# Two graph layers on one core: another order of work in layer 1's step, sum banks cleared by ScalarE, selections in fewer instructions, the three additions placed apart

## The chip, the core and the metric

One core of a Trainium2 chip runs the kernel. TensorE (PE) multiplies matrices, VectorE (DVE) and ScalarE (ACT) work element by element, GpSimd (POOL) issues the gathers by index and does one multiplication per node group, SyncE (SP) issues the other transfers. Each engine runs its own list of instructions in order; waits on semaphores are all that ties the lists together, so a wait at the head of an engine's list holds everything behind it on that engine. The metric is device time in microseconds of one execution: 1339.12 us, the median of 3 runs (1336.27 to 1339.72).

## The reference, cut to what matters

3125 nodes with 256 numbers each, 50,000 edges sorted by destination, 8 heads of 32.

```python
h = relu(layernorm(x));  x = x + segment_sum((h @ W)[src] * edge_weight, dst) + b     # layer 0
h = relu(layernorm(x))                                                               # layer 1:
q, k, v = h @ Wq + bq, h @ Wk + bk, h @ Wv + bv
logits = sum(q[dst] * k[src], per head) / sqrt(32)
m = segment_max(logits, dst)
ex = exp(logits - m[dst]);  denom = segment_sum(ex, dst)
out = segment_sum(v[src] * ex / (denom[dst] + 1e-16), dst) + (h @ Wskip + bskip)
y = layer_norm(h + out @ Wo + bo) * g1 + be1
x = x + layer_norm(y + relu(y @ W1 + b1) @ W2 + b2) * g2 + be2
```

## The kernel before, in words

**Tiling.** The sorted edges are packed into 416 tiles of 128 edges, and 16 tiles make a chunk `c`, 26 chunks in all. The nodes are 25 classes `k` of 125. A tile's edges all end in one class, and a chunk meets at most three classes.

**Layer 0** (up to about 616 us) gathers rows of `h`, sums them on TensorE, and writes three tables to memory: keys and values (`kv_tab`), queries (`q_tab`), and rows for the end of layer 1 (`ux_tab`).

**Layer 1** is the part that changes. TensorE, VectorE and ScalarE each run a loop `for c in range(-1, C + 5)` whose body is one step, written out by hand as a list of calls; each call names a piece of work and the chunk or class that it belongs to (`sums(c - 1, 0)`: tile 0 of the chunk one behind). This written order, with the semaphores, is all that sets the order of the work. For a chunk:

- GpSimd gathers 16 tiles of keys and values (L539). There are two sets of 16 buffers, so chunk `c + 2` may be gathered only when `rows(c, k)` on VectorE (L1222) has read chunk `c`. Between two gathers stands `attention` of one class (L520).
- `queries` (L1539): TensorE picks each edge's query, two tiles (a pair) at a time, 12 matrix instructions in two banks of sums used in turn. `products` (L1111) multiplies a pair by the gathered keys, `logits` (L1118) reduces it. A bank is free for the next pair but one when its product is done.
- The segment maximum: `logits_across` (L1552) turns the logits over; scans on VectorE run forward and backward along the edges and, by small matrix products `to_heads` (L1558) and `to_tiles` (L1567, L1570), across tiles. `pick_start` (L1158, L1159) selects a tile's start value, the `ends` instructions (L1135, L1174) select a tile's last value. `max_by_edge` (L1577) turns the maximum back, `minus_max` subtracts, `exps` (ScalarE) takes the exponential.
- `rows` scales the values (four tiles at a time), `edge_to_node` on ScalarE (L649, L653) builds the matrix that says which node each edge ends in, and `sums` (L1605) adds 4 tiles per group into three banks, `SUMS_B`, one for each class of the chunk.
- `adds_b` (L1235) adds the three banks to `node_sums` in SBUF once all 16 tiles are in. Then `zero_b` (L1593) clears the banks for the next chunk, and only then may its first sum start. `carry`, `factors` and `rescale` (L1244) correct a class that goes on from the chunk before for its larger maximum.
- For each finished class: `inverse_sums`, `attention`, `attention_across` (L1621), `output` (L1629), a norm, `up` (L1650) in two halves with `relus` (L721) behind each, `down` (L1664) in two halves, the second norm, the store.

Class numbers that choose an address are read from a table at run time (`class_rows`, L303), which stands in an engine's list as a load and a register instruction.

## Time and profile before

| | us |
|---|---|
| median of 3 runs | 1339.12 |
| profiled execution, device time | 1335.81 |
| its span in the trace | 1334.0 |
| PE busy | 1087.9 (82%) |
| DVE busy | 889.3 (67%) |
| POOL busy | 856.2 (64%) |
| ACT busy | 549.0 (41%) |

The busy times are those of the whole span, over parts with different limits; layer 1 is the part after about 616 us. Matrix instructions overlap, so the time that one takes from the next is the difference of two starts, not its duration. The chain that ended last is put at 29% on PE, 26% on POOL, 17% on DMA, 15% on "issue" and 9% on DVE.

### The profile page before, as it was taken

To read this page: it belongs to the slowest core of one execution; us is meant where nothing else is said; L and a number is where in the kernel's file an instruction comes from. 1 tells how busy PE (TensorE), PEld (TensorE's weight loads), DVE (VectorE), ACT (ScalarE), POOL (GpSimd) and SP (SyncE) were. 2 spreads that over 40 slices of the span, in tenths; PEclk is the share of its full clock that TensorE was granted. 3 is DMA by queue.
4 is the path that set the end of the run, shared out by engine and by line. 5 is a ranking of instruction groups with operands and counts; after the bars stand their busy time and mean duration, and the time that the engine had idled before them with its cause. 6 is when DMAs were issued, how large, how long until landed. Compare 5 with 4: busy or idle time off the path is not lost.

```text
span 1334.0 us, 22100 instructions
## 1 busy us (share of the span) xinstructions
PE 1087.9 (82%) x5442; PEld 791.0 (59%) x5442; DVE 889.3 (67%) x2353; ACT 549.0 (41%) x1500; POOL 856.2 (64%) x885
## 2 busy tenths in 40 slices
PE   0269777878878778755779999999999999999996
PEld 0156545555545445423456777777777777777875
DVE  7727454454454454335778888888888889888862
ACT  3101111111111111132646766676667667666752
POOL 2477777777777777727566666666666666666500
PEclk9998779788788887787889999999999999999999
DMA  8363464444444454438766777777777777777500
GB/s 255 112 207 116 143 189 143 142 155 141 143 155 139 146 157 135 149 118 275 222 212 210 222 220 226 222 222 217 216 218 218 220 221 218 215 228 220 173 15 20
DMA packets 104559, 239.20 MB, mean 179 GB/s; under 512 B 18159, under 2 KB 51291, under 8 KB 104442
## 3 DMA queue, kind: packets, MB, share of 16 engines
q0 software_dynamic: 53504, 164.28, 41.3%
q1 hardware_dynamic: 50938, 73.51, 17.3%
q8 instruction: 55, 0.90, 0.3%
q14 instruction: 62, 0.51, 0.1%
HBM read 212.81 MB, written 24.92 MB: 178 GB/s over the span
## 4 chain that ended last, share of the span: by engine, by line
PE 29%; POOL 26%; DMA 17%; issue 15%; DVE 9%; ACT 1%; DVEq 1%; POOLq 0%; SPq 0%; ACTq 0%
POOL gather_region L539 21%; PE ps L1398 13%; DMA gather_region<-h_tab,src_e 11%; DMA gather_region<-kv_tab,src_e 4%; POOL gather_region L511 3%; PE ps L1426 3%; PE ps L1433 3%; PE ps L1605 2%; POOL slot_region L520 2%; PE ps L1664 2%; DVE wide_region L1111 1%; PE ps L1539 1%; DVE node_sums L1235 1%; PE ps L1650 1%; DMA final_region<-q_tab 1%
## 5 line engine op out<-in xcount | busy, mean ns | idle before, releaser
L539 POOL DMA_INDIRECT gather_region<-kv_tab,src_e x416 | 415.6, 999 | 240.4 <-issue 115.4
L511 POOL DMA_INDIRECT gather_region<-h_tab,src_e x416 | 397.7, 956 | 144.5 <-issue 91.1
L1398 PE MATMUL ps<-gather_region,wide_region 128*128 128x256 f32 x832 | 268.9, 472 | 96.5 <-DMA gather_region<-h_tab,src_e 92.5
L1398 PEld LDWEIGHTS ps<-gather_region,wide_region 128*128 128x128 f32 x832 | 187.1, 238 | 170.2 <-issue 142.6
L1605 PE MATMUL ps<-wide_region,slot_region 128*128 128x264 f32 x832 | 262.5, 415 | 6.8 <-issue 5.4
L1539 PE MATMUL ps<-final_region,slot_region 128*128 x1248 | 185.9, 284 | 48.7 <-DMA final_region<-q_tab 26.0
L1111 DVE TENSOR_TENSOR wide_region<-gather_region,ps 128x512 f32<-128x512 f32 x208 | 141.9, 682 | 79.2 <-DMA gather_region<-kv_tab,src_e 44.8
L1539 PEld LDWEIGHTS ps<-final_region,slot_region 128*128 128x128 bf16 x1248 | 123.2, 100 | 109.6 <-issue 69.2
L1605 PEld LDWEIGHTS ps<-wide_region,slot_region 128*128 128x128 f32 x832 | 136.6, 193 | 26.1 <-issue 12.4
L1118 DVE TENSOR_REDUCE logits<-wide_region 128x16 f32<-128x512 f32 x208 | 140.0, 674 | 0.2
L649 ACT ACTIVATE wide_region<-iota_j,loc_e 128x128 f32<-128x128 f32 x416 | 131.9, 393 | 0.1
L1222 DVE TENSOR_TENSOR wide_region<-gather_region,exps 128x1024 f32<-128x1024 f32 x104 | 126.2, 1214 | 0.2 <-ACT exps L681 0.2
L936 DVE TENSOR_SCALAR wide_region<-iota_j,loc_e,w_e 128x128 f32<-128x128 f32 x416 | 111.8, 360 | 0.1
L640 ACT ACTIVATE slot_region<-slot_region 128x512 bf16<-128x512 f32 x104 | 65.5, 630 | 86.7 <-PE ps L1539 84.4
L1650 PE MATMUL ps<-slot_region,w_up 128*128 128x128 f32 x800 | 98.3, 276 | 3.1 <-DVE slot_region L1298 1.8
L973 DVE TENSOR_TENSOR slot_region<-ps,wide_region 128x512 f32<-128x512 f32 x25 | 17.3, 691 | 124.1 <-PE ps L1426 124.1
L1650 PEld LDWEIGHTS ps<-slot_region,w_up 128*128 128x128 f32 x800 | 95.2, 192 | 5.5 <-ACT slot_region L713 2.0
L1664 PE MATMUL ps<-w_down,slot_region 128*128 128x256 f32 x400 | 94.2, 379 | 0.0
L1664 PEld LDWEIGHTS ps<-w_down,slot_region 128*128 128x128 f32 x400 | 74.1, 190 | 9.3
L945 DVE TENSOR_TENSOR gather_region<-ps,gather_region 128x256 f32 x78 | 32.9, 422 | 65.6 <-PE ps L1398 56.9
L636 ACT ACTIVATE slot_region<-final_region,minus_p 128x512 f32<-128x512 bf16 x104 | 74.4, 715 | 3.1 <-issue 2.2
L653 ACT ACTIVATE slot_region<-wide_region 128x512 f32<-128x512 f32 x104 | 65.5, 630 | 5.6 <-PE ps L1605 2.4
(294 smaller groups left out, 1214.8 us busy)
## 6 DMA issues: line engine op xcount, KB each, us to landing
final_region<-q_tab SPq DMA_DIRECT2D x78, 187.5 KB
final_region<-loc_lin SPq DMA_DIRECT2D x26, 512.0 KB, 6.8
gather_region<-h_tab,src_e POOLq DMA_INDIRECT x416, 3.7
gather_region<-kv_tab,src_e POOLq DMA_INDIRECT x416, 4.5
kv_tab<-slot_region SPq DMA_DIRECT2D x25, 250.0 KB
ux_tab<-slot_region SPq DMA_DIRECT2D x25, 250.0 KB
slot_region<-ux_tab SPq DMA_DIRECT2D x25, 250.0 KB
q_tab<-slot_region SPq DMA_DIRECT2D x25, 187.5 KB
```

The costliest lines, as they stand in the source:

```text
L511: pool.indirect_dma_start(G0[:, par * CT + j, :], None, h0_tab, bass.IndirectOffsetOnAxis(src_e[:, t:t + 1], 0)).then_inc(landed[(par * CT ...
L539: pool.indirect_dma_start(KV[:, par * CT + j, :], None, kv_tab, bass.IndirectOffsetOnAxis(src_e[:, t:t + 1], 0)).then_inc(landed[(par * CT ...
L649: last = A_(AB[:, t, :], iota_j[:, :], ACT.Abs, bias=loc_e[:, e:e + 1], scale=-1.0)
L936: last = V.tensor_scalar(A0[:, c % 2, 4 * g + t, :], iota_j[:, :], loc_e[:, e:e + 1], w_e[:, e:e + 1], ALU.is_equal, ALU.mult)
L1111: V.tensor_tensor(PR[:, u % 2], KV[:, par * CT + 2 * u:par * CT + 2 * u + 2, 0:D], bank(u % 2).rearrange("p (t d) -> p t d", d=D), ALU.mul ...
L1118: V.tensor_reduce(L[:, c % 2, 2 * u:2 * u + 2, :], PR[:, u % 2].rearrange("p t (h d) -> p t h d", d=HD), AX.X, ALU.add).then_inc(S["logit_ ...
L1222: V.tensor_tensor(R[:, k, :, :, 0:HD], KV[:, j:j + 4, D:2 * D].rearrange("p t (h d) -> p t h d", d=HD), EX[:, c % 2, 4 * k:4 * k + 4, :].u ...
L1398: mm(one(sums_a(par), r[t]), A0[:, par, j, :], G0[:, par * CT + j, :], start=False, stop=True, skip_group_check=True).then_inc(S["l0_mm"], 1)
L1539: last = mm(bank(u % 2)[:, t * D:(t + 1) * D], OT[:, k % 2, e, :], rows[:, x * D:(x + 1) * D], start=(x == 0), stop=(x == 2))
L1605: mm(one(SUMS_B[:, :, 0:AW], sum_role[t]), A1[:, k % 2, t, :], R[:, k, t].rearrange("p h d -> p (h d)"), start=False, stop=True, skip_grou ...
L1650: last = mm(bank(7)[:, m % 4 * P:(m % 4 + 1) * P], W1[:, b, m * P:(m + 1) * P], N1T[:, b * P:(b + 1) * P], start=(b == 0), stop=(b == 1))
L1664: last = mm(bank(7)[:, 0:D], F1[:, m, :], W2[:, m, :], start=False, stop=(m == FK - 1), skip_group_check=True)
```

## The change

1. `zero_b` leaves TensorE. ScalarE clears the three banks with one instruction over 3 x 264 columns (a copy scaled by 0); a new semaphore `z_ready` tells TensorE's `sums(c, 0)`. Only chunk 0 is still cleared by TensorE.
2. `adds_b` becomes `add_b(c, r)`, three calls at two places. The class numbers of VectorE are read once a step (`late_classes`) in place of three times.
3. `pick_start` is one instruction with an accumulated output in place of two. The two `ends` selections and `c_sel` are `tensor_tensor` with a broadcast column in place of `tensor_scalar`.
4. On GpSimd `attention` stands behind the step's second gather in place of its fourth.
5. TensorE waits for one semaphore over four weight transfers in place of three, at the same place.
6. The lists of calls of TensorE, VectorE and ScalarE in layer 1's step are written in another order.

```diff
-            q(W0, w_view(a["L0_gnn_W"])).then_inc(S["w0_in"], 16)
+            q(W0, w_view(a["L0_gnn_W"])).then_inc(S["weights_in"], 16)
...
-                        if j == 3 and 0 <= c - 4 < NC:
+                        if j == 1:
                             attention(c - 4)
...
+            def zero_b(c):
+                if not 1 <= c < C:
+                    return
+                act.wait_ge(S["ag_added"], 3 * c)
+                A_(SUMS_B[:, :, 0:AW], ones[:, 0:1].unsqueeze(2).to_broadcast([P, 3, AW]), ACT.Copy, scale=0.0
+                   ).then_inc(S["z_ready"], 1)
...
-                V.tensor_scalar(ends[:, 0, :], sel_t[:, :], F1s[:, P - 1:P], None, ALU.mult).then_inc(S["ends_ready"], 1)
+                V.tensor_tensor(ends[:, 0, :], sel_t[:, :], F1s[:, P - 1:P].to_broadcast([P, CT]), ALU.mult).then_inc(S["ends_ready"], 1)
...
-                link(V.tensor_tensor(pick[:, k, :], bank(2)[:, at_:at_ + CT], sel_t[:, :], ALU.mult))
-                link(V.tensor_reduce(start[:, k:k + 1], pick[:, k, :], AX.X, ALU.add))
+                link(V.scalar_tensor_tensor(pick[:, k, :], bank(2)[:, at_:at_ + CT], 1.0, sel_t[:, :], ALU.mult, ALU.mult,
+                                            accum_out=start[:, k:k + 1]))
...
-                V.tensor_scalar(c_sel[:, c % 2, :], iota_j[0:H, :], LOCP[:, c:c + 1], None, ALU.is_equal
+                V.tensor_tensor(c_sel[:, c % 2, :], iota_j[0:H, :], LOCP[:, c:c + 1].to_broadcast([H, P]), ALU.is_equal
...
-            def adds_b(c):
...
+            def late_classes(c):
+                if not 0 <= c < C:
+                    return
+                dve.load(late_regs[0:3], CUVW[0:1, c, 0:3])
+                late[0:3] = [dve.snap(r, min_val=0, max_val=NC - 1) for r in late_regs[0:3]]
+                if c > 0:
+                    dve.load(late_regs[3:4], CUVW[0:1, c - 1, 0:1])
+                    late[3] = dve.snap(late_regs[3], min_val=0, max_val=NC - 1)
+
+            def add_b(c, r):
+                if not 0 <= c < C:
+                    return
+                if r == 0:
+                    dve.wait_ge(S["ag_done"], CT * (c + 1))
+                    ge(dve, S["scaled"], c + 1)
+                ge(dve, S["ag_added"], 3 * c + r)
+                s_ = one(ACCB, late[r])
+                V.tensor_tensor(s_, SUMS_B[:, r, 0:AW], s_, ALU.add).then_inc(S["ag_added"], 1)
...
-            def zero_b(c):
...
+                    if k == 0:
+                        ge(pe, S["z_ready"], c)
+                        if c == 0:
+                            for r in range(3):
+                                mm(SUMS_B[:, r, 0:AW], zb[:, 0:P], zb[:, 0:AW], start=True, stop=True,
+                                   skip_group_check=True)
...
-                adds_b(c - 2)
+                add_b(c - 2, 0)
+                add_b(c - 2, 1)
```

**TensorE, from the second half of `up` to the first sums of the next chunk, before.** L1650 is `up`, L1593 the clearing, L1552 `logits_across`, L1612 and L1613 the load of the tiles' class places, L1605 a sum.

```order
L1650 MATMUL ps<-slot_region,w_up 128x128 x8
L1593 MATMUL ps<-zeros_b 128x264 x3
L1552 MATMUL ps<-ident,logits 128x128
L1612 TENSOR_LOAD role_row
L1613 ISA
L1605 ISA
L1605 MATMUL ps<-wide_region,slot_region 128x264
```

**The same place in the change.** L1607 is `carry`, L1672 `up`, L1643 `attention_across`, L1574 `logits_across`, L1627 a sum.

```order
L1607 MATMUL ps<-c_diag,c_sel 128x8
L1672 MATMUL ps<-slot_region,w_up 128x128 x8
L1643 MATMUL ps<-ident,slot_region 128x128 x2
L1574 MATMUL ps<-ident,logits 128x128
L1634 TENSOR_LOAD role_row
L1635 ISA
L1627 ISA
L1627 MATMUL ps<-wide_region,slot_region 128x264
L1627 ISA
L1627 MATMUL ps<-wide_region,slot_region 128x264
```

The three clearing instructions are gone, `attention_across` stands ahead of the first sum, and the sums come four in a row. In a step before, the 16 sums stand in 13 separate groups with other work between; in the change in 5 (tiles 0 to 3, 4, 5 to 8, 9 to 11, 12 to 15).

**VectorE, from the first `rows` of a step, before.** L1222 is `rows`, L1118 `logits`, L1205 a small part of the carry, L1111 `products`, L303 the load of class numbers, L1235 an addition.

```order
L1222 TENSOR_TENSOR wide_region<-gather_region,exps 128x32x32
L1118 TENSOR_REDUCE logits<-wide_region 128x16
L1205 SCALAR_TENSOR_TENSOR c_diag<-ident,c_s 8x8
L1111 TENSOR_TENSOR wide_region<-gather_region,ps 128x512
L303 TENSOR_LOAD class_rows
L304 ISA
L1235 ISA
L1235 TENSOR_TENSOR node_sums<-ps,node_sums 128x264
L1235 ISA
L1235 TENSOR_TENSOR node_sums<-ps,node_sums 128x264
L1235 ISA
L1235 TENSOR_TENSOR node_sums<-ps,node_sums 128x264
```

**The same place in the change.** L1233 is `rows`, L1129 `logits`, L1258 an addition, L1122 `products`, L1216 the part of the carry, L1275 and L1277 `inverse_sums`.

```order
L1233 TENSOR_TENSOR wide_region<-gather_region,exps 128x32x32
L1129 TENSOR_REDUCE logits<-wide_region 128x16
L1258 ISA
L1258 TENSOR_TENSOR node_sums<-ps,node_sums 128x264 x2
L1122 TENSOR_TENSOR wide_region<-gather_region,ps 128x512 x2
L1258 ISA
L1258 TENSOR_TENSOR node_sums<-ps,node_sums 128x264
L1216 SCALAR_TENSOR_TENSOR c_diag<-ident,c_s 8x8
L1275 ISA
L1275 TENSOR_SCALAR rde<-node_sums 128x8
L1277 RECIPROCAL rd<-rde 128x8
L1129 TENSOR_REDUCE logits<-wide_region 128x16 x2
```

Two additions follow the first `rows` almost at once, two products stand ahead of the third, and no class numbers are loaded in between. From the end of this `rows` to the start of `products(c + 1, 1)` VectorE's list held 18 instructions before (loads not counted) and holds 28 in the change.

**ScalarE, behind the first matrix of `edge_to_node`, in the change.** L651 and L655 are `edge_to_node`, L669 `carry_exp`, L731 the first half of `relus`, L683 the clearing, L676 `factors`.

```order
L651 ACTIVATE wide_region<-iota_j,loc_e 128x128 x4
L655 ACTIVATE slot_region<-wide_region 128x512
L669 ACTIVATE c_s<-c_d 8x1
L731 ACTIVATE slot_region<-ps,b_new 128x128 x4
L683 ACTIVATE ps<-ones 128x3x264
L676 ACTIVATE fac<-ps 128x8
L651 ACTIVATE wide_region<-iota_j,loc_e 128x128 x4
```

The clearing is new in this list; it stands behind the first half of `relus` and ahead of `factors`.

## Rows read from the trace of the kernel before

**Rows 1.** Windows: length, busy us of PE, PEld, DVE, ACT, POOL, clock, DMA, GB/s

```profile
616.00:701.00 85.00, 63.58 (x318) 39.90 (x317) 69.14 (x151) 42.03 (x104) 54.35 (x55) 0.86 0.74 230
701.00:1277.00 576.00, 553.48 (x3395) 429.81 (x3396) 496.36 (x1184) 384.15 (x1096) 374.67 (x366) 0.99 0.70 213
1277.00:1334.00 57.00, 45.59 (x263) 38.01 (x261) 22.65 (x57) 23.48 (x78) 2.01 (x2) 0.99 0.06 19
```

**Rows 2.** Timeline: start, duration, first and last forward scan of the full steps

```profile
701.34 0.48 DVE L1166 TENSOR_TENSOR_SCAN f2s<-breaks,start,ps 128x128 f32<-128x128 f32 x1
...
1276.98 0.48 DVE L1166 TENSOR_TENSOR_SCAN f2s<-breaks,start,ps 128x128 f32<-128x128 f32 x1
```

**Rows 3.** Groups by line, 701 to 1277 us: busy, mean ns | idle before, releasers

```profile
L539 POOL DMA_INDIRECT gather_region<-kv_tab,src_e x344 | 344.9, 1003 | 183.0 <-issue 95.1 <-DVE wide_region L1222 87.4
...
L1539 PE MATMUL ps<-final_region,slot_region 128*128 x1038 | 148.6, 276 | 14.0 <-DVE wide_region L1111 11.9 <-ACT slot_region L640 0.9 <-issue 0.9
L1111 DVE TENSOR_TENSOR wide_region<-gather_region,ps 128x512 f32<-128x512 f32 x174 | 118.8, 683 | 47.0 <-DMA gather_region<-kv_tab,src_e 38.0 <-PE ps L1539 8.6 <-issue 0.3
L1118 DVE TENSOR_REDUCE logits<-wide_region 128x16 f32<-128x512 f32 x175 | 117.9, 674 | 0.0
...
L1222 DVE TENSOR_TENSOR wide_region<-gather_region,exps 128x1024 f32<-128x1024 f32 x88 | 106.4, 1209 | 0.0
...
L1235 DVE TENSOR_TENSOR node_sums<-ps,node_sums 128x264 f32 x66 | 28.5, 432 | 17.8 <-issue 11.5
```

**Rows 4.** Timeline of PE in one step: start, duration, [idle before]

```profile
1059.61 0.51 PE L1593 MATMUL ps<-zeros_b 1*128 1x264 bf16 x3
...
1060.89 0.71 PE L1605 MATMUL ps<-wide_region,slot_region 128*128 128x264 f32 x2 [0.43 <-ACT slot_region L653]
...
1067.99 0.91 PE L1539 MATMUL ps<-final_region,slot_region 128*128 x6 [1.35 <-DVE wide_region L1111]
...
1081.10 1.50 PE L1605 MATMUL ps<-wide_region,slot_region 128*128 128x264 f32 x6
1082.44 0.82 PE L1539 MATMUL ps<-final_region,slot_region 128*128 x6
1083.09 0.61 PE L1605 MATMUL ps<-wide_region,slot_region 128*128 128x264 f32 x2
1083.63 0.38 PE L1585 MATMUL ps<-c_diag,c_sel 8*128 8x8 f32 x2
```

**Rows 5.** Timeline of DVE in the same step

```profile
1061.90 0.23 DVE L1135 TENSOR_SCALAR ends<-sel_t,f1s 128x16 f32<-128x16 f32 x1
...
1066.89 0.69 DVE L1111 TENSOR_TENSOR wide_region<-gather_region,ps 128x512 f32<-128x512 f32 x1 [2.23 <-DMA gather_region<-kv_tab,src_e]
...
1076.29 0.17 DVE L1158 TENSOR_TENSOR pick<-ps,sel_t 128x16 f32<-128x16 f32 x1
1076.49 0.17 DVE L1159 TENSOR_REDUCE start<-pick 128x1 f32<-128x16 f32 x1
...
1080.92 1.21 DVE L1222 TENSOR_TENSOR wide_region<-gather_region,exps 128x1024 f32<-128x1024 f32 x1
```

**Rows 6.** Timeline of ACT in the same step

```profile
1060.26 0.63 ACT L653 ACTIVATE slot_region<-wide_region 128x512 f32<-128x512 f32 x1
1062.96 0.38 ACT L688 ACTIVATE slot_region<-ps 128x256 f32<-128x256 f32 x1 [2.07 <-PE ps L1621]
...
1081.30 1.14 ACT L721 ACTIVATE slot_region<-ps,b_new 128x128 f32<-128x128 f32 x4
```

**Rows 7.** Timeline of POOL in the same step

```profile
1059.26 0.94 POOL L539 DMA_INDIRECT gather_region<-kv_tab,src_e  x1 [0.30 <-issue]
1060.61 1.40 POOL L520 TENSOR_TENSOR slot_region<-node_sums,rd 128x256 f32<-128x256 f32 x1 [0.41 <-DVE rd L1256]
...
1082.40 0.94 POOL L539 DMA_INDIRECT gather_region<-kv_tab,src_e  x1 [4.17 <-DVE wide_region L1222]
```

**Rows 8.** The gathers' time from issue to landing, 701 to 1277 us

```profile
DMA to landing us min/median/max: 3.4/4.4/7.6
```

More of the change, by code:

```diff
@@ L1173, in backward_ends @@
                 link(scan(B1s[:, :], BRK[:, c % 2, 1:P + 1], F2s[:, :], -BIG, True))
-                V.tensor_scalar(ends[:, 1, :], sel_t[:, :], B1s[:, 0:1], None, ALU.mult).then_inc(S["ends_ready"], 1)
+                V.tensor_tensor(ends[:, 1, :], sel_t[:, :], B1s[:, 0:1].to_broadcast([P, CT]), ALU.mult).then_inc(S["ends_ready"], 1)
             def backward_carry(c):
@@ L1586, in carry @@
                    ).then_inc(S["cs_done"], 1)
-            def zero_b(c):
-                if not 0 <= c < C:
-                    return
-                ge(pe, S["ag_added"], 3 * c)
-                for r in range(3):
-                    mm(SUMS_B[:, r, 0:AW], zb[:, 0:P], zb[:, 0:AW], start=True, stop=True, skip_group_check=True)
             def sums(c, j):
@@ L1700, in _ @@
                 logits_across(c)
                 sums(c - 1, 0)
+                sums(c - 1, 1)
+                sums(c - 1, 2)
+                sums(c - 1, 3)
+                to_heads(c, 0)
                 queries(c + 1, 1)
-                sums(c - 1, 1)
-                attention_across(c - 3)
-                to_heads(c, 0)
-                sums(c - 1, 2)
-                queries(c + 1, 2)
-                output(c - 3)
+                sums(c - 1, 4)
+                output(c - 3)
+                to_tiles(c, 0)
@@ new lines, in _ @@
+                down(c - 4, 0)
+                to_heads(c, 1)
+                sums(c - 1, 5)
+                sums(c - 1, 6)
+                sums(c - 1, 7)
+                sums(c - 1, 8)
+                to_tiles(c, 1)
+                queries(c + 1, 2)
+                queries(c + 1, 3)
+                down(c - 4, 1)
+                max_by_edge(c)
+                queries(c + 1, 4)
+                queries(c + 1, 5)
+                sums(c - 1, 9)
+                sums(c - 1, 10)
+                sums(c - 1, 11)
@@ L1712 @@
+                norm_across(c - 3)
+                sums(c - 1, 12)
+                sums(c - 1, 13)
+                sums(c - 1, 14)
+                sums(c - 1, 15)
+                queries(c + 1, 6)
+                up(c - 3, 0)
 def kernel(**inputs):
```

122 lines of the change are left out of this document (46 added, 76 removed).

## The prediction, made before the changed kernel was run

> **What bounds the kernel now.** I read the page's 40 slices first, then windows, then in the full steps the groups by line, the waits and one step of each engine's timeline. Layer 0 (to 616 us) is left alone: edit 5 merges waits that stood one behind the other. The full steps of layer 1 run from the scan at 701.34 to the one at 1276.98 [rows 2]: 22 steps in 575.6 us, **26.2 us a step**. In that window PE is busy 553.5 of 576 us, 25.2 us a step, and idle 1.0; DVE is busy 22.6 and ACT 17.5; the clock is 0.99 of full, the upper of its two levels (2.4 GHz) [rows 1]. So TensorE is the bound there, and the reader is to see two things behind its figure.
>
> First, its idle time comes from elsewhere. The largest group is `queries` waiting for VectorE's `products`, 11.9 us, and `products` itself waited 38.0 us for gathered rows, 1.7 us a step [rows 3]. In the step shown `products(c + 1, 1)` waited 2.23 us for a gather and PE then 1.35 us for that product [rows 4, 5]. Gathers land 3.4 to 7.6 us after issue, 4.4 in the middle [rows 8].
>
> Second, "busy" is not all work. Three sums in a row (x6, since each is two matrix instructions) take 1082.44 - 1081.10 = 1.34 us, 0.45 each; one sum alone takes 1083.63 - 1083.09 = 0.54 [rows 4]. A sum that stands alone between other work costs some 0.1 us more.
>
> GpSimd isn't the bound: a gather comes every 0.94 + 0.30 us, and it idles 87.4 us in the window for `rows` to free buffers [rows 3, 7].
>
> **The change part by part**, per step, against 26.2 us.
>
> *Clearing off TensorE.* Three instructions in 0.51 us go [rows 4]: **-0.5**. ScalarE gets one instruction of 792 columns. The trace has none of this size: 256 columns take 0.38 us and 512 take 0.63 [rows 6], 0.25 per 256, so my estimate is 0.38 + 536 x 0.25/256 = 0.90 us. From below it can't be under the 0.63 of 512 columns; from above, three such pieces would be 3 x 0.38 = 1.15, and with a slow write to three banks perhaps twice that, 2.3. I take 0.9. ScalarE has 26.2 - 17.5 = 8.7 us free, so its busy time costs nothing; what counts is whether it is done in time. The chain is now: last sum of a chunk, two additions (1.0 us, from a mean of 432 ns [rows 3] and a wait between them), two products (1.2), third addition (0.4), clearing (0.9), 3.7 us with handovers. ScalarE's list has the first half of `relus` ahead of it, which waits for `up`'s first half (about 2.4 us behind the last sum) and takes 1.14 us [rows 6]: clearing then ends at about 4.8. Meanwhile TensorE has a query pair (0.65 us, from 1082.44 to 1083.09 [rows 4]), `up` (1.8), two query pairs (1.3), `carry` (0.3), `up` (1.8), `attention_across` and `logits_across` (0.7): 6.5 us. The clearing is hidden with 1.7 us to spare; that is its price if the cover goes: every us beyond it costs one per step.
>
> *Sums in groups.* 13 groups become 5. At most 8 x 0.1 = 0.8 goes, at least 0 if the surcharge belongs to the neighbour (it also occurs behind a small matrix with a wait). I take **-0.5**.
>
> *VectorE's instructions.* Two instructions of 0.17, started 0.20 apart, become one with an accumulated output, twice a step [rows 5]; an estimate of 0.25 each saves 0.3. The `ends` selections take 0.23 as `tensor_scalar` where a `tensor_tensor` of the same 16 columns takes 0.17 [rows 5], saving 0.1 for both. `c_sel` I leave at zero between -0.1 and +0.1. The loads of class numbers ahead of the additions cost 11.5 us "issue" in the window, 0.5 a step [rows 3]; the new load stands just ahead of `forward`, which has to wait for `to_tiles` anyway, so I take 0.3 of it as saved (0 to 0.5). Together VectorE gets about 0.7 us shorter, which brings its work and small gaps to some 23.2 us. That is worth nothing by itself while TensorE is the bound; it is cover.
>
> Against the `ends` and `c_sel` edits speaks a rule. The trace has `tensor_scalar` at 0.23 us, slower than `tensor_tensor` at 0.17. The Trainium skill (VectorE: DVE Perf Modes, "The perf-mode tier table") says that an fp32 `tensor_scalar` from SBUF runs at 2x and `tensor_tensor` at 1x. By the rule the three swaps would add an estimated 8 + 8 + 67 ns, 2 us over all steps, where the rows make them save 2; for 16 columns the trace disagrees with the rule, for `c_sel`'s 128 it has no row.
>
> *The gather's margin.* This is the largest term. I count VectorE's list from the end of the first `rows` to the start of `products(c + 1, 1)`, with 0.60 for a product or reduce (683 and 674 ns less the overlap of two neighbours), 1.13 for `rows` [rows 3], 0.45 for a scan, 0.18 for a small one. Before: 4 products and reduces, 3 additions, 2 `rows`, 1 scan, 8 small and the 0.5 of loads: 2.4 + 1.5 + 2.3 + 0.45 + 1.45 + 0.5 = 8.6, with PE's wait of 0.4 about 9.0 us. The fourth gather, which that product needs, starts at 1082.40 + 3 x 1.25 = 1086.15, 4.0 us behind the end of `rows` [rows 5, 7]. Margin 5.0 us: inside 3.4 to 7.6, hence waits up to 2.2. After: 8 products and reduces, 3 additions, 3 `rows`, 3 scans, `rescale`, 10 small: 4.8 + 1.4 + 3.4 + 1.35 + 0.35 + 1.8 = 13.1 us. GpSimd issues two gathers (to 2.8 us), then `attention` waits for `inverse_sums`, which VectorE ends at 0.6 + 1.0 + 1.2 + 0.4 + 0.55 = 3.75; with its 1.40 us [rows 7] the third gather starts at 5.45, the fourth at 6.7. Margin 6.4 us, 1.4 more; for the pair before it the margin is likewise some 6. Waits of 1.06 us in the mean (38.0 over 36) then nearly vanish. The wait of 1.0 us that GpSimd gets ahead of `attention` costs nothing: 16 gathers at 1.25, some long ones (1 us more), `attention` with handovers 1.6 and this wait make 23.7.
>
> Through it PE's 1.0 us of idle time falls. At best by 1.0, at least by 0; I take **-0.5**, since each bunch of queries is now tied more tightly to VectorE, whose 23.2 us leave it little slack.
>
> *Sum.* 26.2 - 0.5 - 0.5 - 0.5 = 24.7; walking through one step of both lists with these pitches I find no wait of TensorE over 0.4 us, and get 23.8 to 24.2. I take **24.6 us**. 22 steps x 1.6 = 35 us. The three lighter steps at the start of layer 1 (PE busy only 63.6 of 85 us [rows 1]) lose some of their waits for additions and gathers: 3. The end (57 us, a chain through single classes [rows 1]) keeps its order of dependences: 0 to 1. In all 39: 1335.8 - 39 = 1297 us for the profiled execution. The median of the runs is 3.3 above that execution, so **1300 us**.
>
> **Rivals.**
> - *VectorE becomes the bound.* For: 23.2 us of work in 24.6, and faster steps want more of the DMA engines (0.70 x 26.2/24.6 = 0.75), so landings lengthen. Against: the margins above. With 1.0 of gather waits and 1.2 of waits for TensorE left it is 25.4 us a step: 22 x 0.8 + 3 = 21 saved, 1318.
> - *Full effect.* All idle time and all surcharges go: 26.2 - 0.5 - 0.8 - 1.0 = 23.9, 22 x 2.3 + 4 = 55 saved, 1284. Against: six queries' handovers a step must all fit.
> - *No change.* The busy time of PE doesn't shrink (the surcharge is not in the groups) and new waits eat the 0.5 of clearing: 26.1, 1337.
> - *ScalarE's clearing becomes the wait; slower.* It has one place: TensorE's first sum of a chunk. It needs 6.5 us; the chain is 4.8. It decides from 1.7 us more on, and the kernel is slower than before once it ends over 1.7 + 1.6 = 3.3 us late, as when VectorE comes to its additions 3 us behind the last sum because `exps`, in ScalarE's list behind two norms, holds the first `rows`. With 4.5 us late the step is 27.4: 22 x 1.2 = 26 more, 1365. Against it: 8.7 us of free time on ScalarE.
>
> **How the numbers follow.** Forecast (24.2 to 25.0 a step, 1291 to 1309) 0.50; VectorE bound 0.23; full effect 0.14; no change 0.06; clearing late 0.07. A measurement of this kernel tells 0.3% (4 us) from no change. Faster takes the first three cases with a little of the others' edges, 0.87; same 0.05; slower 0.08. The range leaves out the two last cases and the tail of full effect: 1282 to 1325.
>
> **What would show it.** Right: steps of 24 to 25 us between forward scans; PE busy over 96% of the window; gather waits of `products` under 0.5 us a step; no wait of a sum for ScalarE's clearing, which takes about 0.9 us; single-instruction picks near 0.25. Wrong: sums that wait for the clearing; `queries` that wait for `products` over 1 us a step; gathers of a step that start late because `attention` waits long; a step still at 26 with fewer sum groups, which would say that the surcharge was never the groups'.

## The result, and the profile after

The changed kernel takes **1331.15 us** (median; 1323.46 to 1337.52) against 1339.24 us for the kernel before (1335.66 to 1345.61; 15 executions of each): a ratio of 0.9941, 95% interval 0.9918 to 0.9963. It is faster, by 8 us and not by 39; 1300 us was wrong, and the time lies above the range of 1282 to 1325.

The profiled execution has a span of 1329.4 us. First two of the windows of [rows 1] again, with the same columns:

```profile
616.00:701.00 85.00, 62.87 (x306) 41.90 (x306) 68.67 (x152) 43.20 (x105) 56.28 (x55) 0.80 0.74 230
701.00:1277.00 576.00, 538.97 (x3364) 438.70 (x3362) 498.82 (x1194) 401.91 (x1127) 367.50 (x367) 0.99 0.71 214
```

And the first and last forward scan of the full steps, as in [rows 2]:

```profile
702.79 0.48 DVE L1177 TENSOR_TENSOR_SCAN f2s<-breaks,start,ps 128x128 f32<-128x128 f32 x1
...
1273.54 0.48 DVE L1177 TENSOR_TENSOR_SCAN f2s<-breaks,start,ps 128x128 f32<-128x128 f32 x1 [0.24 <-DVE pick L1169]
```

A step takes 570.75 / 22 = **25.9 us** (before 26.2, forecast 24.6). PE's busy share of the window is 538.97 / 576 = 0.936, so 24.3 us a step (before 25.2) and 1.7 idle (before 1.0). Its work did get shorter; more than half of that turned into new idle time. So the new idle time is what has to be explained, not the busy time.

The waits of the same window name it (engine, line, what was waited for: total us, times, longest):

```profile
DVE wide_region L1122 <- DMA gather_region<-kv_tab,src_e: 31.2, 20, 2.8
...
PE ps L1580 <- DVE ends L1146: 16.4, 17, 2.2
...
PE ps L1627 <- DVE wide_region L1233: 6.5, 12, 0.6
...
PE ps L1561 <- issue: 5.6, 21, 0.3
PE ps L1627 <- issue: 4.2, 8, 0.7
```

The wait for gathers hardly fell: 31.2 us against 38.0 [rows 3]. But it now comes in 20 waits where before it came in 36. Sorted by pair, all but the last stand ahead of `products(c + 1, 0)`, the step's first pair, one in nearly every step; before, 11 stood there and 17 ahead of `products(c + 1, 1)` (701 to 1240 us). TensorE has a wait that it did not have: `to_heads` (L1580) for the end values of the forward scan, 16.4 us; the four rows of PE above hold 32.7 of its 37.0 us of idle time. And no row says that a sum waited for ScalarE's clearing.

One step of PE, in the place of [rows 4]:

```profile
1034.93 0.27 PE L1574 MATMUL ps<-ident,logits 128*128 128x128 f32 x1
1035.04 1.95 PE L1627 MATMUL ps<-wide_region,slot_region 128*128 128x264 f32 x8
1038.81 0.21 PE L1580 MATMUL ps<-ends,sel_h 128*8 128x16 f32 x2 [1.83 <-DVE ends L1146]
1039.06 0.93 PE L1561 MATMUL ps<-final_region,slot_region 128*128 x6
1040.49 0.71 PE L1627 MATMUL ps<-wide_region,slot_region 128*128 128x264 f32 x2 [0.51 <-issue]
```

The same step of VectorE, in the place of [rows 5]:

```profile
1033.85 1.22 DVE L1233 TENSOR_TENSOR wide_region<-gather_region,exps 128x1024 f32<-128x1024 f32 x1
1037.53 0.69 DVE L1122 TENSOR_TENSOR wide_region<-gather_region,ps 128x512 f32<-128x512 f32 x1 [2.47 <-DMA gather_region<-kv_tab,src_e]
1038.14 0.41 DVE L1135 TENSOR_TENSOR_SCAN f1s<-breaks,ps 128x128 f32<-128x128 f32 x1
1038.58 0.17 DVE L1146 TENSOR_TENSOR ends<-sel_t,f1s 128x16 f32<-128x16 f32 x1
...
1042.42 0.17 DVE L1169 SCALAR_TENSOR_TENSOR pick<-ps,sel_t 128x16 f32<-128x16 f32 x1 [0.59 <-PE ps L1589]
1042.52 0.08 DVE L1169 DVE_READ_ACCUMULATOR pick<-ps,sel_t 128x1 f32 x1
...
1062.91 0.69 DVE L1122 TENSOR_TENSOR wide_region<-gather_region,ps 128x512 f32<-128x512 f32 x1 [1.05 <-DMA gather_region<-kv_tab,src_e]
```

VectorE stands 2.47 us at 1037.53 in front of `products(c + 1, 0)`, for a gather. Behind it in its queue is `forward_ends(c)` (scan, then `ends`), whose input has lain ready since TensorE's turning of the logits at 1035.2. TensorE gets through its sums, then stands 1.83 us for `ends`, and 0.51 us more at the next bunch of sums.

Why the gather is late, from GpSimd and SyncE one step on (in the place of [rows 7]; the bracket is the idle time before; SPq is SyncE's queue):

```profile
1054.83 0.94 POOL L541 DMA_INDIRECT gather_region<-kv_tab,src_e  x1 [3.42 <-DVE wide_region L1233]
1056.08 0.95 POOL L541 DMA_INDIRECT gather_region<-kv_tab,src_e  x1 [0.31 <-issue]
1058.44 0.61 POOL L522 TENSOR_TENSOR slot_region<-node_sums,rd 128x256 f32<-128x256 f32 x1 [1.42 <-DVE rd L1277]
1059.20 0.98 POOL L541 DMA_INDIRECT gather_region<-kv_tab,src_e  x1
```

```profile
1053.60 0.33 SPq L443 DMA_DIRECT2D out_x<-slot_region  x1
1054.87 0.30 SPq L438 DMA_DIRECT2D slot_region<-ux_tab  x1
1055.22 0.36 SPq L401 DMA_DIRECT2D final_region<-loc_lin  x1
```

The product that waits at 1062.91 needs the second gather, issued at 1056.08: 6.8 us earlier. VectorE would have come to it at 1061.86, so the margin (from the issue of a pair's second gather to VectorE being free for its product) is 5.8 us. Just around these issues SyncE starts the store of the output, the load of `ux` (250 KB) and the load of places (512 KB). The page has their sizes (issues, KB each, us to landing):

```profile
final_region<-loc_lin SPq DMA_DIRECT2D x26, 512.0 KB, 7.4
...
slot_region<-ux_tab SPq DMA_DIRECT2D x25, 250.0 KB
```

In the kernel before, the same loads went out ahead of the step's first gather, which started at 1082.40 [rows 7]:

```profile
1080.51 0.30 SPq L438 DMA_DIRECT2D slot_region<-ux_tab  x1
1080.86 0.36 SPq L401 DMA_DIRECT2D final_region<-loc_lin  x1
```

```profile
1083.65 0.95 POOL L539 DMA_INDIRECT gather_region<-kv_tab,src_e  x1 [0.30 <-issue]
```

```profile
1089.72 0.69 DVE L1111 TENSOR_TENSOR wide_region<-gather_region,ps 128x512 f32<-128x512 f32 x1 [1.08 <-DMA gather_region<-kv_tab,src_e]
```

So the new order of work moved the two against each other: the load of places was issued 1.5 us ahead of the first gather, and is now issued 0.4 us behind it (medians of the steps: 1.8 ahead, 0.3 behind).

Over all gathers from 701 to 1240 us, in the place of [rows 8] (the kernel before has a median of 4.5 in this window):

```profile
DMA to landing us min/median/max: 3.4/5.1/8.6
```

The groups of the edited lines, in the place of [rows 3] (busy us, mean ns | idle before):

```profile
L683 ACT ACTIVATE ps<-ones 128x792 f32<-128x792 f32 x22 | 18.7, 852 | 0.0
L522 POOL TENSOR_TENSOR slot_region<-node_sums,rd 128x256 f32<-128x256 f32 x22 | 13.5, 615 | 33.9 <-DVE rd L1277 33.9
...
L1209 DVE TENSOR_TENSOR c_sel<-iota_j,loc_first 8x128 f32<-8x128 f32 x22 | 6.0, 275 | 0.0
...
L1146 DVE TENSOR_TENSOR ends<-sel_t,f1s 128x16 f32<-128x16 f32 x22 | 3.9, 176 | 0.8
```

### The profile page after: what moved, and what is told of

The parts are those of the page before. It is cut to its first block and busy times, and to the rows that moved or that the text cites. A ratio compares the mean times of both kernels' runs of the same rounds, so it can differ in the third digit from the quotient of the medians.

```text
span 1329.4 us, 21921 instructions
## 1 busy us (share of the span) xinstructions
PE 1062.1 (80%) x5367; PEld 796.4 (60%) x5367; DVE 886.4 (67%) x2353; ACT 566.4 (43%) x1525; POOL 849.3 (64%) x885
## 5 line engine op out<-in xcount | busy, mean ns | idle before, releaser
L541 POOL DMA_INDIRECT gather_region<-kv_tab,src_e x416 | 426.7, 1026 | 218.6 <-issue 105.8
L1422 PE MATMUL ps<-gather_region,wide_region 128*128 128x256 f32 x832 | 265.5, 468 | 100.5 <-DMA gather_region<-h_tab,src_e 93.6
L1627 PE MATMUL ps<-wide_region,slot_region 128*128 128x264 f32 x832 | 218.7, 403 | 11.8 <-DVE wide_region L1233 6.5
L1561 PE MATMUL ps<-final_region,slot_region 128*128 x1248 | 176.6, 284 | 43.5 <-DMA final_region<-q_tab 28.3
L1122 DVE TENSOR_TENSOR wide_region<-gather_region,ps 128x512 f32<-128x512 f32 x208 | 138.9, 682 | 61.4 <-DMA gather_region<-kv_tab,src_e 34.1
L1627 PEld LDWEIGHTS ps<-wide_region,slot_region 128*128 128x128 f32 x832 | 152.4, 195 | 38.8 <-issue 17.2
L1129 DVE TENSOR_REDUCE logits<-wide_region 128x16 f32<-128x512 f32 x208 | 134.5, 666 | 0.9
L651 ACT ACTIVATE wide_region<-iota_j,loc_e 128x128 f32<-128x128 f32 x416 | 132.0, 390 | 0.0
L1233 DVE TENSOR_TENSOR wide_region<-gather_region,exps 128x1024 f32<-128x1024 f32 x104 | 126.5, 1218 | 0.0
L1672 PE MATMUL ps<-slot_region,w_up 128*128 128x128 f32 x800 | 100.0, 279 | 5.7 <-ACT slot_region L731 3.9
L1672 PEld LDWEIGHTS ps<-slot_region,w_up 128*128 128x128 f32 x800 | 93.3, 192 | 7.1 <-issue 4.4
L655 ACT ACTIVATE slot_region<-wide_region 128x512 f32<-128x512 f32 x104 | 65.6, 631 | 69.0 <-PE ps L1627 66.5
L731 ACT ACTIVATE slot_region<-ps,b_new 128x128 f32<-128x128 f32 x200 | 57.0, 371 | 50.5 <-PE ps L1672 50.5
```

Of the source, the lines that this page charges most:

```text
L541: pool.indirect_dma_start(KV[:, par * CT + j, :], None, kv_tab, bass.IndirectOffsetOnAxis(src_e[:, t:t + 1], 0)).then_inc(landed[(par * CT ...
L651: last = A_(AB[:, t, :], iota_j[:, :], ACT.Abs, bias=loc_e[:, e:e + 1], scale=-1.0)
L1122: V.tensor_tensor(PR[:, u % 2], KV[:, par * CT + 2 * u:par * CT + 2 * u + 2, 0:D], bank(u % 2).rearrange("p (t d) -> p t d", d=D), ALU.mul ...
L1129: V.tensor_reduce(L[:, c % 2, 2 * u:2 * u + 2, :], PR[:, u % 2].rearrange("p t (h d) -> p t h d", d=HD), AX.X, ALU.add).then_inc(S["logit_ ...
L1233: V.tensor_tensor(R[:, k, :, :, 0:HD], KV[:, j:j + 4, D:2 * D].rearrange("p t (h d) -> p t h d", d=HD), EX[:, c % 2, 4 * k:4 * k + 4, :].u ...
L1422: mm(one(sums_a(par), r[t]), A0[:, par, j, :], G0[:, par * CT + j, :], start=False, stop=True, skip_group_check=True).then_inc(S["l0_mm"], 1)
```

## The experiments

The theory: `products(c + 1, 0)` stands in front of the scan in VectorE's queue and waits for a gather that SyncE's transfers delay. The rivals: the waits come from the DMA engines being full, wherever the product stands; the loss is elsewhere (`attention` ahead of two gathers, ScalarE's clearing, the new instruction forms). All runs had five rounds; medians, and ratios to the kernel before, whose own medians beside them were 1339.19 to 1340.28 us. "Step" is between the 4th and the 26th forward scan, over 22.

**Where the product stands.** In the changed kernel, one line moved.

```diff
+                forward_ends(c)
                 products(c + 1, 0)
-                forward_ends(c)
```

> The changed kernel with one line moved: products(c+1, 0) stands behind forward_ends(c) on VectorE, no longer ahead of it. Theory A (the product waits for the step's first pair of gathers and holds the forward scan, so TensorE's to_heads waits 0.8 us a step and loses 0.5 us more at the load behind it): to_heads then waits for nothing, the gather wait itself falls only by the 0.6 us of the scan, from 1.4 to about 0.8 us a step; 0.8 to 1.3 us a step less on TensorE, 1305 to 1316 us. Theory B (TensorE is paced by its own list, the wait at to_heads only moves elsewhere): within 0.3% of the changed kernel, 1327 to 1335 us.

Measured: 1305.57 us, ratio 0.9745 (0.9714 to 0.9776), step 24.85. The wait for gathers stayed; what stands behind it changed:

```profile
DVE wide_region L1122 <- DMA gather_region<-kv_tab,src_e: 24.9, 20, 3.1
...
PE ps L1589 <- DVE sv L1165: 10.7, 12, 1.3
```

`to_heads` no longer waits for the forward scan, and 26 us come back with the gathers as late as before. What remains is that the next link, `forward_carry` (`sv`), still stands behind the product. So it goes behind that too:

```diff
-                products(c + 1, 0)
                 forward_ends(c)
                 rows(c - 1, 2)
                 forward_carry(c)
                 forward_starts(c)
+                products(c + 1, 0)
```

> The changed kernel with products(c+1, 0) on VectorE moved further back, behind forward_starts(c), so that to_tiles(c, 0) on TensorE no longer stands behind it either. In a1 (product behind forward_ends, 1305.6 us) VectorE still waited 25 us for gathers in 549 us and TensorE 10.7 us for forward_starts. Theory A (the wait for the step's first gathers costs what stands behind it on VectorE and is waited for by TensorE): both waits fall, the gather wait by the 1.7 us that the product is later; another 0.5 us a step, 1292 to 1300 us. Theory B (what is left in a1 is TensorE's own work and the product is now late for query pair 2): no better than a1, 1303 to 1312 us.

Measured: **1288.24 us, ratio 0.9616 (0.9579 to 0.9653)**, step 24.0: the fastest of all, 4 us below the range expected, and better than both kernels. Its windows and waits from 701 to 1240 us:

```profile
701.00:1240.00 539.00, 529.47 (x3393) 437.45 (x3392) 504.29 (x1209) 406.58 (x1140) 355.58 (x366) 1.00 0.75 229
```

```profile
PE ps L1561 <- issue: 6.4, 21, 0.6
...
DVE wide_region L1122 <- DMA gather_region<-kv_tab,src_e: 2.2, 5, 0.7
```

PE is busy 98% of it. Over all gathers the landings hardly changed (median 4.8 us against 5.1), and the step's second gather took 7.8 us in the median against 7.1:

```profile
DMA to landing us min/median/max: 3.4/4.8/8.7
```

In the step shown below the second gather is issued at 1003.44 and its product starts at 1012.13. The margin is 8.7 us instead of 5.8 and covers the slowest landing, 8.7 us.

```profile
1003.44 0.95 POOL L541 DMA_INDIRECT gather_region<-kv_tab,src_e  x1 [0.30 <-issue]
```

```profile
1012.13 0.67 DVE L1122 TENSOR_TENSOR wide_region<-gather_region,ps 128x512 f32<-128x512 f32 x1
```

The counter-test puts the changed kernel's order of these two into the kernel before, alone:

```diff
-                forward_ends(c)
                 products(c + 1, 0)
+                forward_ends(c)
```

> The kernel before with products(c+1, 0) on VectorE ahead of forward_ends(c), as in the changed kernel, instead of behind it; nothing else. Theory A (that place is what cost the change its gain): the gather wait that the kernel before has at products(c+1, 0) or (c+1, 1) comes to stand ahead of the scan and TensorE's to_heads waits for it: slower than the kernel before by 8 to 25 us, 1348 to 1365 us. Rival (the place costs only in the changed order, where TensorE comes to to_heads with little behind it): within 0.3%, 1335 to 1344 us.

Measured: 1350.36 us, ratio 1.0091 (1.0063 to 1.0119), step 26.45, with the same wait of TensorE as the changed kernel:

```profile
PE ps L1558 <- DVE ends L1135: 18.3, 19, 3.7
```

So this swap costs 11 us by itself in the kernel before and 26 us in the changed one. The waits of TensorE account for the 11: the new wait for `ends` is 18.3 us, while its waits for `products` fell from 11.9 us to 4.6. Why the swap costs twice as much in the changed kernel was not tried apart; the wait for `ends` is not longer there (16.4 us).

**Why the gather is late.** The load of places cut to one partition from chunk 2 on. The kernel leaves out nearly all the bytes of this load, and TensorE picks the queries by stale places; its instructions stay the same:

```diff
-                    q(LB[:, par, :], loc_lin[c * CE:(c + 1) * CE].partition_broadcast(P)).then_inc(lb_in[par], 16)
+                    rows_ = P if c < 2 else 1
+                    q(LB[0:rows_, par, :], loc_lin[c * CE:(c + 1) * CE].partition_broadcast(rows_)).then_inc(lb_in[par], 16)
```

> The changed kernel in which the load of the edges' places (512 KB, a broadcast to 128 partitions) is cut to one partition from chunk 2 on; so the queries of those chunks are picked with stale places. Theory A (SyncE's three transfers, 887 KB, are issued within 2 us of the step's first two gathers and make them land late, 6.8 to 8 us behind their issue): the wait of the first product for gathers falls from 1.4 to under 0.4 us a step, and the time to 1300 to 1312 us. Theory B (the first gathers land late for a reason of their own, such as the start after GpSimd's pause): the wait stays at 1.2 or more and the time above 1325 us.

Measured: 1301.04 us, ratio 0.9705 (0.9677 to 0.9732), step 24.55, in the changed order otherwise. From 701 to 1240 us the waits for gathers fall from 28.8 us to 6.2, and the median landing from 5.1 to 4.5 us:

```profile
DVE wide_region L1123 <- DMA gather_region<-kv_tab,src_e: 6.2, 8, 1.3
```

The bytes of SyncE's transfer delay the gathers. Issuing it behind the three queries instead, with all its bytes:

```diff
                 if c < C:
-                    load_tiles(c)
                     load_queries(c)
+                    load_tiles(c)
                     load_breaks(c)
```

> The changed kernel with one line moved on SyncE: the 512 KB load of the edges' places stands behind the three query loads, which start some 4 us later, and no longer within a microsecond of the step's first gather. Theory A (those 512 KB make the first pair of gathers land late): the wait of products(c+1, 0) for gathers falls from 1.4 to under 0.6 us a step, 1302 to 1315 us. Rival (any transfer in the step's traffic delays the gathers alike, so the loads only trade places and the next pairs are late): 1325 us or more.

Measured: 1305.99 us, ratio 0.975 (0.9712 to 0.9789), step 24.66, wait for gathers 13.0 us. Both moves at once (the product behind the starts, the places behind the queries):

> Both moves of b1 and a5 together on the changed kernel. Theory A: each removes the same wait, so together they give hardly more than the better of them: 1290 to 1300 us, gather waits under 5 us in 549 us. Rival (two separate costs): the two gains add, under 1285 us.

Measured: 1296.28 us, ratio 0.9669 (0.9631 to 0.9707), step 24.19: 8 us *slower* than the product's move alone, with waits for gathers of 11.2 us where under 5 were expected:

```profile
DVE wide_region L1122 <- DMA gather_region<-kv_tab,src_e: 11.2, 19, 1.4
```

Sorted by their place in the step, the gathers show what the two moves did (medians of the steps from 701 to 1240 us, in us from issue to landing; a minus sign puts the load ahead; the last column has VectorE's largest waits for gathers, by pair):

| | load of places behind gather 1 | gather 1 | gather 2 | gather 3 | gather 4 | largest waits |
|---|---|---|---|---|---|---|
| kernel before | -1.8 | 4.5 | 5.5 | 4.9 | 6.7 | pair 1: 12.4, pair 2: 18.9 |
| changed kernel | 0.3 | 6.0 | 7.1 | 4.8 | 6.5 | pair 1: 28.8 |
| nearly no bytes of places | 0.3 | 5.0 | 5.8 | 5.2 | 7.0 | pair 1: 6.2 |
| places behind the queries | 5.8 | 5.0 | 5.7 | 6.7 | 7.7 | pair 1: 6.7, pair 4: 5.5 |
| product behind the starts | 0.3 | 5.8 | 7.8 | 4.7 | 6.4 | pair 4: 2.0 |
| both moves | 5.7 | 4.9 | 5.4 | 6.7 | 7.6 | pair 2: 2.9, pair 4: 8.1 |

Both ways of keeping the 512 KB off the first two gathers bring the second one from 7.1 us back to 5.7 or 5.8, near the 5.5 of the kernel before. With its bytes kept, the load delays gathers 3 and 4 instead. Once the step's first pair has its margin, the early place is the better one, and the move only hands the delay to later pairs. The two cures are rivals, not a sum. Nor are the DMA engines simply full: in the fastest kernel their share is 0.75, higher than in the changed one (0.73 from 701 to 1240 us), and hardly any wait is left. What the load of `ux` and the store beside it add was not tried apart.

**The other suspects.** The clearing back on TensorE (three instructions a chunk, as before), in the changed kernel:

```diff
-                zero_b(c - 1)
...
-                        ge(pe, S["z_ready"], c)
-                        if c == 0:
+                        ge(pe, S["ag_added"], 3 * c)
+                        if True:
```

> The changed kernel with the three clearing matrix instructions back on TensorE, just ahead of the first sum of each chunk, and none on ScalarE. If TensorE's busy time is the bound (the prediction): 0.5 us a step more, some 12 us, 1342 to 1345 us. If TensorE's waits for VectorE swallow it (Theory A: a step is set by the chain from the gathers through the product and the scan to to_heads, which has the wait behind the clearing): the 0.5 us go into the wait at to_heads, within 0.3%, 1327 to 1335 us.

Measured: 1329.35 us, ratio 0.9929 (0.9902 to 0.9956), step 25.72. The 0.5 us that it adds to TensorE cost nothing: the wait for `ends` takes it up.

```profile
PE ps L1579 <- DVE ends L1145: 6.7, 10, 1.2
```

The same edit, with `products(c + 1, 0)` behind `forward_starts(c)` as in the fastest kernel:

> b1 (products(c+1, 0) behind forward_starts, 1288.2 us, steps of 24.0 us, TensorE busy 98% of the full steps) with the clearing of the sum banks back on TensorE. Theory (TensorE's own work is the bound once it waits for nothing; in a3, with waits, the same edit cost nothing): the clearing now costs its 0.3 to 0.5 us in each of 25 steps, 1296 to 1301 us. Rival (ScalarE's clearing never helped; other engines set 24.0 us): 1286 to 1292 us.

Measured: 1304.93 us, ratio 0.9733 (0.9708 to 0.9757), step 24.60. Here it costs 0.6 us a step, 16.7 us in all, more than the 8 to 13 that I expected. Counted from start to start, the three clearing instructions take 0.44 us of a step and their neighbours 0.14 us more. The mirror image, clearing on ScalarE in the kernel before (its waits for weights are merged into one there too, all ahead of layer 0):

```diff
+                zero_b(c - 1)
...
-                ge(pe, S["ag_added"], 3 * c)
-                for r in range(3):
+                ge(pe, S["z_ready"], c)
+                for r in range(3 if c == 0 else 0):
```

> The kernel before with only the clearing moved to ScalarE (ahead of factors), and one semaphore for the weights. Here the three additions stand right ahead of TensorE's clearing and logits_across, and TensorE still waits for products and gathers. Theory (TensorE's waits swallow it, as in a3; and the path from additions to the first sum gets longer by ScalarE's 0.85 us and what it has ahead): within 0.3% or slower, 1336 to 1350 us. Rival (0.5 us a step come off TensorE's busy time): 1326 to 1330 us.

Measured: 1339.44 us, ratio 0.9997 (0.9977 to 1.0018), step 26.24: nothing. In 701 to 1240 us PE is busy 507.0 us against 518.1 in the kernel before: the time left its busy share and came back as idle time. One new wait is about as large as the idle time that came (11 us). `logits_across` (L1558 in this kernel) now waits for `factors`, which stands right behind the clearing in ScalarE's list, and the clearing itself waits for the three additions:

```profile
PE ps L1558 <- ACT fac L674: 11.9, 20, 0.9
```

So this order does not hide ScalarE's clearing, while the changed order does.

`attention` behind the fourth gather instead of the second, in the changed kernel:

```diff
-                        if j == 1:
+                        if j == 3:
```

> The changed kernel with attention on GpSimd behind the fourth gather again. Theory A says that only the first pair of gathers is late and its landing isn't touched by attention behind it: attention_across on TensorE may come up to 1 us later, the pause of 1.4 us ahead of attention goes; within 0.3%, 1327 to 1335 us. Rival: the early attention delays gathers 3 to 16 so that the next step's gathers start late; then this gains 5 us or more, under 1326 us. Other rival: a late attention holds attention_across, which stands ahead of logits_across on TensorE: slower, above 1340 us.

Measured: 1330.35 us, ratio 0.9929 (0.9902 to 0.9956), step 25.82, no difference. GpSimd's wait for `rd` ahead of `attention` goes (30.9 us to none in 701 to 1240 us), its wait for `rows` grows from 72.2 to 103.4 us, and nothing else follows.

The new instruction forms alone, in the kernel before (`ends` and `c_sel` as `tensor_tensor`, the picks with an accumulated output; the second `ends` and `c_sel` likewise):

```diff
-                V.tensor_scalar(ends[:, 0, :], sel_t[:, :], F1s[:, P - 1:P], None, ALU.mult).then_inc(S["ends_ready"], 1)
+                V.tensor_tensor(ends[:, 0, :], sel_t[:, :], F1s[:, P - 1:P].to_broadcast([P, CT]), ALU.mult).then_inc(S["ends_ready"], 1)
...
-                link(V.tensor_tensor(pick[:, k, :], bank(2)[:, at_:at_ + CT], sel_t[:, :], ALU.mult))
-                link(V.tensor_reduce(start[:, k:k + 1], pick[:, k, :], AX.X, ALU.add))
+                link(V.scalar_tensor_tensor(pick[:, k, :], bank(2)[:, at_:at_ + CT], 1.0, sel_t[:, :], ALU.mult, ALU.mult,
+                                            accum_out=start[:, k:k + 1]))
```

> The kernel before with only the new instruction forms on VectorE (one instruction with an accumulated output for a start value, tensor_tensor for the two ends and c_sel). VectorE gets 0.25 to 0.3 us a step shorter. Theory (this is cover only): the scan chain through TensorE is shorter by it, but TensorE is the bound and VectorE's gather wait takes it up: within 0.3%, 1335 to 1342 us. Rival (VectorE paces the step through products and scans): 0.3 us of each step, 1330 to 1334 us.

Measured: 1340.07 us, ratio 0.9994 (0.9969 to 1.0019), step 26.02: nothing in the median.

**Sums in groups.** In the fastest kernel, sums 9 to 15 spread among the query pairs:

```diff
+                sums(c - 1, 9)
                 max_by_edge(c)
                 queries(c + 1, 4)
+                sums(c - 1, 10)
                 queries(c + 1, 5)
-                sums(c - 1, 9)
-                sums(c - 1, 10)
                 sums(c - 1, 11)
                 norm_across(c - 3)
                 sums(c - 1, 12)
+                queries(c + 1, 6)
                 sums(c - 1, 13)
                 sums(c - 1, 14)
                 sums(c - 1, 15)
-                queries(c + 1, 6)
                 up(c - 3, 0)
```

> b1 with TensorE's sums 9 to 15 in four pieces (9, 10, 11 and 12, 13 to 15) between max_by_edge, two query pairs and the third, in place of two pieces (9 to 11, 12 to 15) behind and ahead of them. If a sum that stands alone costs 0.1 us more: 2 to 3 more lone sums, 0.2 to 0.4 us a step, 1293 to 1298 us. Rival (the surcharge belongs to the neighbour, a small matrix that waits): within 0.3% of b1, 1285 to 1292 us.

Measured: 1305.96 us, ratio 0.9734 (0.9705 to 0.9763), step 24.67: 17.7 us slower, 0.67 a step, and outside both expectations. But the time isn't in the lone sums (PE, one step):

```profile
1012.46 0.61 PE L1627 MATMUL ps<-wide_region,slot_region 128*128 128x264 f32 x2
1012.91 0.82 PE L1561 MATMUL ps<-final_region,slot_region 128*128 x6
```

A lone sum takes 1012.91 - 1012.46 = 0.45 us, no more than one inside a row [rows 4]; the median of the five lone sums of a step is 0.45 as well. Of the 0.67, 0.30 is idle time of TensorE and 0.37 is counted as busy, from start to start. Only 0.04 of that lies in the sums; 0.33 lies in `queries` and `up`. PE's idle before `queries` rose from 6.4 to 11.3 us, and VectorE waits for what now comes later:

```profile
PE ps L1561 <- issue: 11.3, 24, 0.6
DVE logit_minus_max L1224 <- PE ps L1599: 10.7, 20, 0.6
DVE node_sums L1258 <- PE ps L1627: 8.2, 22, 1.7
```

So the order of these pieces matters. That a sum costs a surcharge because it stands alone is not shown, and this run speaks against it. Which of the moved pieces costs the 0.67 stays open.

## Why the prediction was right or wrong

**The step that failed** is in the largest term: "Margin 6.4 us, 1.4 more; for the pair before it the margin is likewise some 6. Waits of 1.06 us in the mean (38.0 over 36) then nearly vanish." The term was to take 0.5 us of idle time from TensorE's step; the idle time grew from 1.0 to 1.7 us instead. The first pair's margin was counted right, 5.8 us. Two things were wrong.

*The landing time.* I set the margin against one spread for all gathers, 3.4 to 7.6 us with 4.4 in the middle [rows 8], and took it to stay as it was. The gathers that matter are the step's first. The change itself made them late, since they now go out together with the load of places: the second one lands in 7.1 us in the median where it took 5.5, and 7.1 us do not fit in 5.8. I never looked at SyncE's queue at that moment. That the load is the cause is shown: nearly without its bytes 6.2 us of waits are left of 28.8, and with all bytes issued 5.5 us later 13.0. A count in a row that I quoted should have warned me. 36 waits in 22 steps are more than one a step, so the pair before waited too.

The margin of `products(c + 1, 1)`, on which I spent the paragraph, was mis-sized. In the step shown its fourth gather starts at 1060.49 and its product here:

```profile
1069.49 0.68 DVE L1122 TENSOR_TENSOR wide_region<-gather_region,ps 128x512 f32<-128x512 f32 x1
```

That is 9.0 us and not 6.4: VectorE's list was counted about right, but 1.6 us of waits now lie in it (1.05 for the first pair's gather and 0.56 for the pick), and `attention` takes 0.61 us in place of 1.40. In the kernel before it was 6.2 us and not 5.0, because the count left out the wait of 1.08 us for the first pair. That this product would stop waiting was forecast; that it did so by such a margin is partly luck.

*What the wait stands in front of.* The change moved `products(c + 1, 0)` from behind `forward_ends(c)` to ahead of it. I counted that move inside VectorE's list, as length, and not as a wait that it places in front of the scan. Where it stood before, it was cheaper: VectorE's 38.0 us of waits for gathers left TensorE 11.9 us of waits for `products` [rows 3]. The same wait ahead of the chain scan, `ends`, `to_heads`, carry, starts, scan stops TensorE, whose next work depends on that chain. The sentence "walking through one step of both lists with these pitches I find no wait of TensorE over 0.4 us" describes a walk without a late gather in it.

Both are shown by the runs: behind `forward_ends` 24.85 us a step, behind `forward_starts` 24.0, the swap alone in the kernel before 0.9% slower. The gain from the last move is not of one cause: with it the first pair's margin also rose to 8.7 us, and its gather waits went altogether.

**The other terms.**
- *Clearing off TensorE, -0.5.* ScalarE's instruction was forecast at 0.90 us and takes 852 ns; no sum waited for it. In the step shown it ends at 1059.5 and the first sum starts at 1061.9, 2.4 us to spare where I said 1.7. Its worth is not -0.5 but depends on the order around it: 0 in the changed kernel, where a wait takes it up; 0 in the kernel before, where TensorE waits behind it; 0.6 a step where PE is busy 98%.
- *Sums in groups, -0.5.* PE's busy time fell by 0.9 us a step (25.2 to 24.3) where clearing and groups had -1.0, so the sum was near. From start to start the 16 sums of a step took 8.4 us before and 7.7 in the change, so this term is -0.7, inside the 0 to 0.8. The clearing's three instructions took 0.46, and 0.3 came back in other instructions, `queries` above all. The surcharge was there: 0.54 us is the median of the lone sums before, against 0.45 in a row. But lone sums between `queries` take 0.45 in the run with the sums apart, so it does not come from standing alone; its cause stays open.
- *VectorE's instructions.* A pick takes 0.17 + 0.08, the 0.25 estimated; `ends` 176 ns where the `tensor_scalar` took 235 and 272; `c_sel` 275 ns, which was left at zero. By the rule of the Trainium skill (VectorE: DVE Perf Modes, "The perf-mode tier table") the swaps to `tensor_tensor` should have cost time; the trace disagrees for the 16 columns of `ends`. For `c_sel`'s 128 columns the `tensor_scalar` before took 272 ns, so the swap cost 3 ns where the prediction's estimate by the rule was 67.
- *GpSimd.* The wait ahead of `attention` was forecast at 1.0 us and is 33.9 / 22 = 1.5; it cost nothing, as forecast, and the fourth gather started 5.9 us behind the end of the first `rows` (at 1060.49 against 1054.5) where I had 6.7, since `attention` itself fell to 0.62 us.
- *Head and end.* Forecast 3 and 0 to 1 us gained. The first full scan came 1.4 us later instead (the granted clock of that stretch was 0.80, before 0.86 [rows 1]), and the end was 1.2 us shorter.

The rival that came nearest is "no change" (26.1 a step), for its second reason: new waits ate most of the gain. "VectorE becomes the bound" said that landings lengthen, for steps that are faster. They did (median 4.4 to 5.0 us from 701 to 1277 us), but with steps of nearly the old length and a DMA share of 0.71 against 0.70, by the place of one load. The clock was 0.99 in this window in both kernels, so none of this is the clock. "Full effect", 23.9 us a step and 1284 us, is nearly what the fastest kernel reaches (24.0 and 1288): the gain I forecast was there, and the position of one line held it back.

## What to carry to other kernels

Before you compare a transfer's margin with a spread of landings, look at what else is issued in the same 2 us, and at whether your change moves it: the landings that decided here were those beside the largest load, not the middle ones. When a wait moves in a queue, price what stands *behind* it, not its length. Here the product was moved out from in front of one instruction of the chain that feeds TensorE; the gather waits stayed (28.8 to 24.9 us), and 26 us of 1331 came back. And an edit that shortens the bound engine's work is worth nothing while a wait takes it up, or when the work comes back as a wait for another engine; the same clearing was worth 0, 0 and 17 us in three orders of work.

## What the runs showed of the hardware

**`attention` takes 615 ns in the changed kernel and 1364 in the one before, with the same operands.** Before, it starts beside VectorE's `rows` (GpSimd, then VectorE, in the kernel before):

```profile
1087.12 1.39 POOL L520 TENSOR_TENSOR slot_region<-node_sums,rd 128x256 f32<-128x256 f32 x1
```

```profile
1086.86 1.19 DVE L1222 TENSOR_TENSOR wide_region<-gather_region,exps 128x1024 f32<-128x1024 f32 x1
```

`rows` ends at 1088.05 and `attention` at 1088.51, 0.46 us later. This holds for every `attention` of the kernel before that starts while `rows` runs, 24 of 25: each ends 0.47 us behind `rows`. One of them started only 0.31 us before the end of `rows` and took 782 ns; the one that met no `rows` took 614. In the changed kernel the one `attention` that starts beside `rows` (at 1285.34) takes 1402 ns. So it stands until `rows` is done. Beside `logits` (a reduce) or `products` (one input from `ps`), as in the changed kernel and in the one with `attention` behind the fourth gather, it takes 615 and 627 ns. The Trainium skill (SBUF — State Buffer, "Who interferes with whom") says that a VectorE instruction with two SBUF inputs and a GpSimd instruction that reads SBUF exclude each other, and the later one is blocked in full; the trace agrees: 1364 ns in the mean beside the one kind, 615 beside the other.

**A second gap near a wait, cause open.** Behind the 1.83 us that PE stood for `ends`, it stood 0.51 us more at the next sums, with no releaser shown ("issue"), where the fastest kernel runs the same place without a gap. That the wait causes the gap is not shown: with nearly no bytes of places there are still 9 such gaps before the sums (3.4 us) with only 3 waits for these `ends` (1.3 us).
